# A recurrence with a routed feed-forward layer: twelve slots fixed after five of eight blocks, and the routing one step later

## The chip, the core and the metric

The kernel runs on one core of one Trainium2 chip. The metric is the device time of one execution in microseconds (us), as the median of several runs. The engines are TensorE (PE; PEld is its weight load), VectorE (DVE), ScalarE (ACT), GpSimd (POOL) and SyncE (SP, which issues most of the plain DMAs). Each has an instruction queue of its own, worked off in order; semaphores tie the queues together.

## What is computed

```python
def reference(x, W, gate_w, w1, w2):          # x: 16 x 256 x 128, float32
    x = x + gru(layernorm(x), W)              # W: 384 x 128
    x = x + ffn(layernorm(x), gate_w, w1, w2) # 8 experts, 128 -> 512 -> 128
    return x

def gru(x, W):
    f, i, hidden = split(x @ W.T, 3)
    log_f = -softplus(softplus(-f) - softplus(-i))   # forget and input, normalised
    log_i = -softplus(softplus(-i) - softplus(-f))
    # h_t = exp(log_f) * h_{t-1} + exp(log_i) * g(hidden), along 256 positions,
    # g(v) = v + 0.5 for v >= 0, sigmoid(v) below
    ...

def ffn(x, gate_w, w1, w2):
    e = argmax(x @ gate_w.T)                  # one expert for each of 4096 tokens
    return gelu(x @ w1[e]) @ w2[e]
```

The first half is a linear recurrence over 256 positions in 16 sequences. The second sends each of the 4096 tokens to one expert only.

## The kernel before

**Blocks.** The 4096 tokens are 8 blocks (`NB`) of 512 (`N`), each 4 tiles of 128. `STEPS` runs i from -5 to 8, and every engine's program is written as one loop over it, in which different blocks are at different stages. In step i: statistics of block i+5 (DVE L369, L373), normalisation of block i+4 (ACT L305), its transpose for i+3 (PE L523, copied by ACT L300 to `xnT`), the forget and input gates of i+3 (PE L548), the hidden gate of i+2 (PE L518), sigmoid and logarithm for i+1 (ACT L285, L295), `gg`, the minimum `sg` and the difference `nd` for i+1 (DVE L391, L405, L420), `F_` for i (ACT L290), `val` and the scan `h` for i (DVE L396, L400), the transpose of `h` (PE L530), the sum `row` (DVE L412), and the gate logits (PE L534, L537).

**Routing.** In the same step i, DVE turns block i's logits into a one-hot choice `O` and adds its counts to a running sum (L415 to L437). PE then makes each token's rank within its expert (RANK, L556 to L560), and DVE at the head of step i+1 the token's row in a table `rows_by_expert` in HBM (`sel` and `place`, L359, L364). POOL scatters the rows with four indirect DMAs per block (L240). Each expert owns a region of 4224 rows of this table. Logits and ranks lie in the bank of the hidden gate of the other of two `gates` tensors, so PE's hidden gate L518 waits for `ranks_used`, which `sel` raises. The conversion of `w1` into two bfloat16 halves (`split_w1`, L352 and L354, four chunks) is spread over DVE's steps 1 to 4.

**Slots.** The second half works on 39 slots (`NS`) of 128 rows, each belonging to one expert. Which rows a slot reads is known only from the counts of all 8 blocks: `n_ready` (PE L566), then 16 small DVE instructions (L444 to L461) write `fill_at` (where each region ends), `slot_at` (first row of each slot) and `slot_w` (its expert's weights). SP stores 8 filler tiles behind the regions' ends (L200) and, when these and all scatters have landed, loads the slots' rows `xg` in groups of 3 (L209). Three loops over `FFN_STEPS` then run the slots in a pipeline: statistics in groups (DVE L481, L490), `rstd` (POOL L264, L266), `xn` (DVE L473), transpose (PE L588), `xh` and `xl` (ACT L317, DVE L486), twelve up products (PE L582 to L584), GELU (ACT L313), down products (PE L596), the sum `yo` (DVE L469) and an indirect DMA of the result (POOL L258).

The order is written out by hand in these loops; no scheduler moves anything.

Of the kernel before, what the change touches and what calls it, by code (L numbers as in the profile page):

```python
# [5 lines left out]
def build_gru_and_routed_ffn(nc, x_in, W_in, gate_w_in, w1_in, w2_in, out):  # L6
# [12 lines left out]
    P = 128  # L19
# [10 lines left out]
    GROUP = 3  # L30
    NG = NS // GROUP
# [5 lines left out]
    LN_EPS, EPS, FLOOR = 1e-5, 1e-8, 1e-25  # L37
    assert REGION % P == 0 and (E - 1) * REGION // P < 256
# [6 lines left out]
    with ctx:  # L45
# [57 lines left out]
        place = sb("place", [P, 2, BT], i32)  # L103
        n_f = sb("n_f", [1, E])
# [7 lines left out]
        past_nt = sb("past_nt", [1, NS, E])  # L112
        e_of = sb("e_of", [1, NS])
        base = sb("base", [1, NS])
        in_e = sb("in_e", [1, NS])
        e_row = sb("e_row", [1, NS])
# [17 lines left out]
        gates = [ctx.enter_context(nc.psum_tensor(f"gates{k}", [P, 3, N], f32)) for k in range(2)]  # L134

        LG_X = [gates[k][:, 2, 0:BT * E] for k in range(2)]
        LG_H = [gates[k][:, 2, BT * E:2 * BT * E] for k in range(2)]
        RANK = [gates[k][:, 2, 2 * BT * E:3 * BT * E] for k in range(2)]
        PU = [gates[0][:, k, :] for k in range(3)]
        PY = [gates[1][:, k, 0:D] for k in range(3)]  # L140
        PX = [T1[:, 0:P], T2[:, 0:P]]
# [5 lines left out]
        lg_x_ready lg_ready route onehot ranks_used run_done rank_ready place_done w1h_done w1l_done  # L147
        n_ready fillers_ready slots_ready fillers_stored stats2 aggr2 ve2_done rstd2_done norm2 xg_turned
# [12 lines left out]
        def is_block(b):  # L161
            return 0 <= b < NB
# [8 lines left out]
        FFN_STEPS = range(-6, NS + 4)  # L171

# [7 lines left out]
        def _(sp):  # L180
# [16 lines left out]

            sp.wait_ge(s["fillers_ready"], 1)
# [3 lines left out]
            next_rows = places(slot_at[0:1, 0:GROUP])  # L202
# [3 lines left out]

            for g in range(NG):
# [8 lines left out]
        def _(pool):  # L216
# [10 lines left out]
            pool.iota(region_part[:], [[REGION // P, E]], base=0, channel_multiplier=0, allow_small_or_imprecise_dtypes=True)  # L227
            pool.iota(slot_no[:], [[1, NS]], base=0, channel_multiplier=0, allow_small_or_imprecise_dtypes=True)
# [13 lines left out]

            for i in STEPS:
                if is_block(b := i - 1):
# [9 lines left out]
            for n in FFN_STEPS:  # L254
# [5 lines left out]
                if (n + 6) % GROUP == 0 and is_slot(n + 6):  # L260
                    g = (n + 6) // GROUP
                    c = slice(g * GROUP, (g + 1) * GROUP)
                    wait(pool, "aggr2", g + 1)
                    pool.tensor_tensor(ve2[:, c], mv2[:, c, 1], ln_eps[:, 0:GROUP], ALU.add).then_inc(s["ve2_done"], 1)  # L264
                    wait(pool, "ve2_done", g + 1)
                    pool.tensor_tensor(rstd2[:, c], ve2[:, c], neg_half[:, 0:GROUP], ALU.pow).then_inc(s["rstd2_done"], 1)  # L266
# [5 lines left out]
        def _(act):  # L272
# [6 lines left out]
            for i in STEPS:  # L279
                if is_block(b := i + 1):  # L280
# [4 lines left out]
                    act.activation(sg[:, q], gates[q][:], ACT.Sigmoid).then_inc(s["sig_done"], 1)  # L285
# [5 lines left out]
                if is_block(b := i + 1):  # L291
# [3 lines left out]
                    act.activation(sg[:, q, 0:2], sg[:, q, 0:2], ACT.Ln, bias=floor[:, 0:1]).then_inc(s["ln_done"], 1)  # L295
# [25 lines left out]
        def _(dve):  # L321
            dve.memset(ones[:], 1.0)
            dve.memset(floor[:], FLOOR)
            dve.memset(scan_ones[:], 1.0)
            dve.memset(O[:, 0, BT], 0.0).then_inc(s["dve_consts"], 1)
# [29 lines left out]

            for i in STEPS:
                if is_block(a := i - 1):
                    wait(dve, "rank_ready", a + 1)
# [267 lines left out]
```

## Time and profile before

| | |
|---|---|
| median of 3 runs | 198.93 us (198.75 to 199.09) |
| the profiled execution | 198.62 us, of which the span is 196.9 us |
| PE, DVE, POOL, ACT busy | 143.0 (73%), 116.0 (59%), 100.9 (51%), 92.5 us (47%) |
| mean granted TensorE clock | 0.82 of full speed |

Times in the rows are microseconds from the start of the span. In the page's line of slices each digit is a fortieth of the span (4.92 us); the clock's digits are tenths of full speed, so 9 is the upper level of 2.4 GHz and 5 the lower of 1.2 GHz. A matmul's duration in the rows holds a pipelined end, so that matmuls overlap.

### The profile page before, as it was taken

The numbers are of one execution on the slowest core, as the hardware profiler recorded it, in microseconds if no ns is written. First come the engines' busy times: TensorE is split into PE (matmuls) and PEld (weight loads), VectorE is DVE, ScalarE is ACT, GpSimd is POOL, SyncE is SP. The second block draws the span as 40 slices with busy tenths as digits, with TensorE's granted clock in tenths as the row PEclk, the third lists the DMA queues.
The fourth block names the chain that finished last, engine by engine and source line by source line (L and its number), as shares of the span: only waits on it lengthen the run. The fifth ranks groups of instructions, "written<-read, shape, count | busy, mean of one in ns | idle before, by whom it ended". The sixth has DMA issues, their size and how long they took to land. (4 is left out here: it accounts for less than half of the span.)

```text
span 196.9 us, 3957 instructions
## 1 busy us (share of the span) xinstructions
PE 143.0 (73%) x1142; PEld 113.4 (58%) x1142; DVE 116.0 (59%) x429; ACT 92.5 (47%) x162; POOL 100.9 (51%) x130
## 2 busy tenths in 40 slices
PE   7986696796976795182700069999999999999900
PEld 2542272744644534082600059999999999999900
DVE  2904788959889998947380265665555655653200
ACT  2359999877485956803000024434444344334200
POOL 3532204807554747434351032777777777777530
PEclk9999799558589969655555557999999999999995
DMA  5999900101000001010123333445211111111000
GB/s 151 255 364 293 254 4 13 44 2 40 13 29 27 30 27 42 27 40 13 40 68 94 81 84 82 111 108 131 65 35 37 32 43 40 36 35 47 19 0 0
DMA packets 15779, 14.06 MB, mean 71 GB/s; under 512 B 2172, under 2 KB 12679, under 8 KB 15760
## 3 DMA queue, kind: packets, MB, share of 16 engines
q1 hardware_dynamic: 13488, 9.60, 17.8%
q0 software_dynamic: 2272, 4.22, 6.8%
q8 instruction: 11, 0.18, 0.4%
q14 instruction: 8, 0.07, 0.1%
HBM read 9.07 MB, written 5.20 MB: 72 GB/s over the span
## 5 line engine op out<-in xcount | busy, mean ns | idle before, releaser
L240 POOL DMA_INDIRECT rows_by_expert<-row,place x32 | 35.7, 1114 | 41.0 <-DVE place L364 33.7
L258 POOL DMA_INDIRECT out_dram<-yo,xg x39 | 38.4, 986 | 12.1 <-issue 9.6
L313 ACT ACTIVATE hid<-gates 128x512 f32<-128x512 f32 x39 | 23.3, 597 | 40.0 <-PE gates L584 40.0
L596 PE MATMUL gates<-w,hid 128*128 x312 | 41.7, 278 | 0.0
L596 PEld LDWEIGHTS gates<-w,hid 128*128 128x128 f32 x312 | 38.2, 194 | 0.0
L582 PE MATMUL gates<-xh,w1h 128*128 128x128 bf16 x156 | 31.6, 228 | 0.6 <-DVE xl L486 0.6
L583 PE MATMUL gates<-xl,w1h 128*128 128x128 bf16 x156 | 31.3, 226 | 0.0
L584 PE MATMUL gates<-xh,w1l 128*128 128x128 bf16 x156 | 31.3, 226 | 0.0
L486 DVE TENSOR_TENSOR xl<-T,xh 128x128 bf16<-128x128 f32 x39 | 11.4, 291 | 28.9 <-ACT xh L317 28.8
L548 PE MATMUL gates<-xnT,WT 128*128 128x512 f32 x32 | 22.2, 832 | 4.3 <-ACT xnT L300 4.3
L588 PE MATMUL T<-ident,xn 128*128 128x128 f32 x39 | 11.4, 297 | 15.3 <-DVE xn L473 15.3
L317 ACT ACTIVATE xh<-T 128x128 bf16<-128x128 f32 x39 | 10.6, 272 | 24.3 <-PE T L588 24.3
L582 PEld LDWEIGHTS gates<-xh,w1h 128*128 x156 | 15.8, 101 | 3.6 <-issue 1.1
L530 PE MATMUL T<-ident,h 128*128 128x128 f32 x32 | 6.4, 336 | 13.4 <-DVE h L400 13.3
L583 PEld LDWEIGHTS gates<-xl,w1h 128*128 x156 | 15.9, 102 | 0.4
L473 DVE TENSOR_SCALAR xn<-xg,mv,rstd 128x128 f32<-128x128 f32 x39 | 14.6, 377 | 2.1 <-POOL rstd L266 2.1
L584 PEld LDWEIGHTS gates<-xh,w1l 128*128 x156 | 15.8, 101 | 0.0
L588 PEld LDWEIGHTS T<-ident,xn 128*128 128x128 f32 x39 | 5.8, 149 | 15.4 <-issue 15.4
L481 DVE BATCH_NORM_STATS2 st<-xg 128x6 f32<-128x128 f32 x39 | 8.7, 279 | 8.4 <-DMA xg<-rows_by_expert 8.4
L469 DVE TENSOR_TENSOR yo<-gates,xg 128x128 f32<-128x128 f32 x39 | 11.0, 283 | 4.1 <-PE gates L596 4.1
L548 PEld LDWEIGHTS gates<-xnT,WT 128*128 128x128 f32 x32 | 7.1, 244 | 10.8 <-issue 5.7
L530 PEld LDWEIGHTS T<-ident,h 128*128 128x128 f32 x32 | 4.2, 169 | 15.4 <-issue 15.0
(103 smaller groups left out, 265.6 us busy)
## 6 DMA issues: line engine op xcount, KB each, us to landing
xg<-rows_by_expert SPq DMA_DIRECT2D x39, 64.5 KB, 1.9
x<-in_L_attn_x_t_dram SPq DMA_DIRECT2D x8, 256.0 KB, 6.4
w<-in_L_ffn_w_dram SPq DMA_DIRECT2D x1, 2048.0 KB, 11.3
out_dram<-yo,xg POOLq DMA_INDIRECT x39, 2.3
rows_by_expert<-filler SPq DMA_DIRECT2D x8, 64.5 KB, 3.4
rows_by_expert<-row,place POOLq DMA_INDIRECT x32, 2.4
W_nat<-in_L_attn_W_dram SPq DMA_DIRECT2D x1, 192.0 KB, 3.4
gw_nat<-in_L_ffn_gate_w_dram SPq DMA_DIRECT2D x1, 4.0 KB
```

Source lines behind the costliest of these rows:

```text
L240: pool.indirect_dma_start(rows, bass.IndirectOffsetOnAxis(place[:, b % 2, t:t + 1], 0), row[:, b * BT + t, :], None, bounds_check=last_row ...
L258: pool.indirect_dma_start(out_rows, bass.IndirectOffsetOnAxis(xg[n - 4][:, D:D + 1].bitcast(i32), 0), yo[r][:], None, bounds_check=last_to ...
L313: act.activation(hid[:, n % 3], PU[n % 3], ACT.Gelu).then_inc(s["gelu_done"], 1)
L469: dve.tensor_tensor(yo[m % RING][:], PY[m % 3], xg[m][:, 0:D], ALU.add).then_inc(s["y_done"], 1)
L473: dve.tensor_scalar(xn2[:, m % 3], xg[m][:, 0:D], mv2[:, m, 0:1], rstd2[:, m:m + 1], ALU.subtract, ALU.mult).then_inc(s["norm2"], 1)
L486: dve.tensor_tensor(xl[:, m % 3], PX[m % 2], xh[:, m % 3], ALU.subtract).then_inc(s["xl_done"], 1)
L548: pe.matmul(gates[q][:, g, :], WT[:, g, :], xnT[:, b % XT], start=True, stop=True)
L582: pe.matmul(o, hi, xh[:, n % 3], start=True, stop=False)
L583: pe.matmul(o, hi, xl[:, n % 3], start=False, stop=False)
L584: ins = pe.matmul(o, lo, xh[:, n % 3], start=False, stop=True)
L588: pe.transpose(PX[m % 2], xn2[:, m % 3], ident[:]).then_inc(s["xg_turned"], 1)
L596: ins = pe.matmul(PY[m % 3], hid[:, m % 3, c * P:(c + 1) * P], w2[:, bass.ds(w + c * D, D)], start=(c == 0), stop=(c == FC - 1))
```

## The change

The logits, ranks and counts get a bank of their own, `LG`. The two `gates` tensors of three banks become one of five: the hidden gate has the middle bank for all blocks, and the pair of forget and input gates alternates between the two banks on either side. PE's hidden gate for block b therefore waits for the `gg` of block b-1.

On DVE the sum `row` and the routing of block i-1 open step i, and `sel` and `place` follow the scan of block i; the statistics of block i+5 close the step. The conversion of `w1` moves from steps 1 to 4 to step -1, two chunks on either side of the first gate work.

After five blocks (`EARLY_BLOCKS`) at least twelve full tiles of rows exist, whatever the tokens choose. DVE plans twelve slots from the counts at that point (`tiles_of_counts`, `plan_early`, in step 5), SP loads their rows as soon as the scatters of five blocks have landed, and the first slots' statistics, norms and transposes, and the up products of slot 0, stand in steps 7 and 8 around the last routing. The remaining 27 slots are planned from all counts: `plan_late_a` after the last `place`, `plan_late_b` inside the first round of the slots' loop. Some PE waits in front of the slots (`place_done`, `w1l_done`) are dropped or moved, since others imply them.

```diff
-        gates = [ctx.enter_context(nc.psum_tensor(f"gates{k}", [P, 3, N], f32)) for k in range(2)]
+        gates = ctx.enter_context(nc.psum_tensor("gates", [P, 5, N], f32))
+        LG = ctx.enter_context(nc.psum_tensor("LG", [P, 512], f32))
+        GATES = [gates[:, 0:3, :], gates[:, 2:5, :]]
+        HIDDEN = gates[:, 2, :]
...
@@ SP
+            sp.wait_ge(s["early_ready"], 1)
+            next_rows = places(slot_at[0:1, 0:GROUP])
+            for q in range(2):
+                sp.wait_ge(rows_scattered[q], 16 * BT * ((EARLY_BLOCKS + 1 - q) // 2))
+            for g in range(EARLY // GROUP):
...
             sp.wait_ge(s["fillers_ready"], 1)
...
@@ POOL
             for i in STEPS:
+                if i == NB - 1:
+                    rstd_of_slots(0)
+                if i == NB:
+                    rstd_of_slots(1)
                 if is_block(b := i - 1):
                     wait(pool, "place_done", b + 1)
@@ DVE
+            def plan_early():
+                after(dve.tensor_scalar(hop[:], nt[:], -float(P), float(REGION), ALU.mult, ALU.add))
+                walk(0, EARLY)
+                after(dve.tensor_scalar(early_cs[:, 1:E + 1], cs[:], float(EARLY), None, ALU.min))
+                dve.tensor_tensor(slot_at[:, 0:EARLY], hops[:, 0:EARLY], slot_rows[:, 0:EARLY], ALU.add).then_inc(s["early_ready"], 1)
+                after(dve.tensor_tensor(taken[:, 0:E], early_cs[:, 1:E + 1], early_cs[:, 0:E], ALU.subtract))
...
             for i in STEPS:
+                if i == NB:
+                    norm_of_slot(1)
+                    stats_of_slots(1)
+                    rest_of_slot(0)
+                    aggregates_of_slots(1)
+                if is_block(a := i - 1):
+                    wait(dve, "lg_x_ready", a + 1)
...
+                if i == NB - 1:
+                    stats_of_slots(0)
+                    aggregates_of_slots(0)
+                if i == NB:
+                    norm_of_slot(2)
+                    rest_of_slot(1)
+                if i == -1:
+                    dve.wait_ge(s["w1_loaded"], 16)
+                    split_w1((0, 1))
...
+                    if a == EARLY_BLOCKS - 1:
+                        tiles_of_counts(0, nt)
...
+                if i == -1:
+                    split_w1((2, 3))
+                if i == EARLY_BLOCKS:
+                    plan_early()
+            plan_late_a()
+            for n in range(0, NS + 4):
...
+                if n == 0:
+                    plan_late_b()
@@ PE
                 if is_block(b := i + 2):
-                    wait(pe, "g_done", b - 1)
-                    wait(pe, "ranks_used", b - 2)
-                    pe.matmul(gates[q][:, 2, :], WT[:, 2, :], xnT[:, b % XT], start=True, stop=True)
+                    wait(pe, "sig_done", b)
+                    wait(pe, "g_done", b)
+                    pe.matmul(HIDDEN, WT[:, 2, :], xnT[:, b % XT], start=True, stop=True)
...
+                if i == NB - 1:
+                    turn_slot(0)
+                    wait(pe, "x2_done", NB)
+                    turn_slot(1)
+                    load_channels(0)
+                    pe.wait_ge(s["w1l_done"], 4)
+                    up_of_slot(0)
+                    turn_slot(2)
...
-            pe.wait_ge(s["place_done"], NB)
-            pe.wait_ge(s["slots_ready"], 1)
```

DVE's queue from the last scan to the first slot's statistics, in the kernel before (`O`, `sel`, `place`: the last block's choice, rank and row; `slot_at`: the plan; `st<-xg`: a group's statistics):

```order
L433 TENSOR_TENSOR O<-pref,bestp 128x32 [waits route]
L437 TENSOR_REDUCE O<-O 128x8 [waits run_done,onehot]
L359 TENSOR_TENSOR sel<-gates,O 128x32 [waits rank_ready]
L364 TENSOR_REDUCE place<-sel 128x4 [waits rows_scattered1,ranks_used]
L444 COPY n_f<-T 1x8 [waits n_ready]
...
L461 TENSOR_SCALAR slot_at<-at_f,fill_f 1x39 [waits route]
L481 BN_STATS st<-xg 128x6 [waits rows_loaded0]
```

The same place in the changed kernel:

```order
L489 TENSOR_TENSOR O<-pref,bestp 128x32 [waits route]
L493 TENSOR_REDUCE O<-O 128x8 [waits run_done,onehot]
L447 TENSOR_SCALAR xn<-xg,mv,rstd 128x128 [waits rstd2_done]
L452 TENSOR_TENSOR xl<-T,xh 128x128 [waits xh_done]
L537 TENSOR_TENSOR sel<-LG,O 128x32 [waits n_ready,rank_ready]
L541 TENSOR_REDUCE place<-sel 128x4 [waits rows_scattered1,ranks_used]
L398 COPY n_f<-LG 1x8
...
L430 TENSOR_SCALAR slot_at<-at_f,fill_f 1x27 [waits route]
L447 TENSOR_SCALAR xn<-xg,mv,rstd 128x128 [waits xg_turned,rstd2_done]
L452 TENSOR_TENSOR xl<-T,xh 128x128 [waits up_done,xh_done]
```

Statistics, norms and remainders of slots 0 to 2 now stand before and between the last routing's instructions, and the plan of the later slots stands before the norm of slot 4.

PE's queue around the last logits, in the kernel before:

```order
L537 MATMUL gates<-gwT,xnT 128x8 x4
L556 MATMUL gates<-O,before 128x32 [waits run_done,onehot]
L557 MATMUL gates<-O,ones 128x32
L558 MATMUL gates<-region_part,ones 128x32
L560 MATMUL gates<-O,ones 128x24
```

and in the changed kernel:

```order
L662 MATMUL LG<-gwT,xnT 128x8 x4
L599 MATMUL T<-ident,xn 128x128 [waits norm2]
L599 MATMUL T<-ident,xn 128x128 [waits norm2,x2_done]
L592 TENSOR_LOAD slot_w [waits early_ready]
L607 ISA [waits xl_done,w1l_done]
...
L599 MATMUL T<-ident,xn 128x128 [waits norm2]
L628 MATMUL LG<-O,before 128x32 [waits run_done,onehot]
```

Three slot transposes and the up products of slot 0 stand between the last logits and the last ranks. Slot 1's up products follow the counts, and the first down products stand behind the transpose of slot 4.

## Rows read from the trace of the kernel before

**Rows 1.** The page, busy tenths and granted clock in 40 slices.

```profile
PEclk9999799558589969655555557999999999999995
```

**Rows 2.** Timeline of PE: start us, us, engine, line, op, out<-in [idle before].

```profile
115.72 0.28 PE L582 MATMUL gates<-xh,w1h 128*128 128x128 bf16 x1 [0.61 <-DVE xl L486]
...
120.17 1.31 PE L596 MATMUL gates<-w,hid 128*128 x8
```

**Rows 3.** Timeline of DVE, last routing to first statistics of a slot.

```profile
97.07 0.19 DVE L415 TENSOR_TENSOR lg_h<-gates,rstd 128x32 f32<-128x32 f32 x1 [2.53 <-PE gates L537]
...
99.25 0.19 DVE L364 TENSOR_REDUCE place<-sel 128x4 int32<-128x32 f32 x1
...
99.79 0.16 DVE L447 CAST fill_at<-fill_f 1x8 int32<-1x8 f32 x1
...
100.25 0.16 DVE L450 TENSOR_TENSOR_SCAN cs<-scan_ones,nt 1x8 f32<-1x8 f32 x1
...
102.96 0.28 DVE L461 TENSOR_SCALAR slot_at<-at_f,fill_f 1x39 int32<-1x39 f32 x1
111.65 0.68 DVE L481 BATCH_NORM_STATS2 st<-xg 128x6 f32<-128x128 f32 x3 [8.42 <-DMA xg<-rows_by_expert]
```

**Rows 4.** Timeline of POOL and of SP's queue, last scatter and loads of slots.

```profile
103.54 0.97 POOL L240 DMA_INDIRECT rows_by_expert<-row,place  x1 [0.30 <-issue]
...
108.34 16.57 SPq L209 DMA_DIRECT2D xg<-rows_by_expert  x22
```

**Rows 5.** Windows, one per block step: us and length, busy of each engine, granted clock, DMA.

```profile
23.85:32.88 9.03, 8.22 (x43) 4.96 (x42) 7.88 (x25) 8.95 (x12) 0.90 (x2) 0.93 0.04 12
32.88:45.20 12.32, 9.59 (x36) 6.55 (x35) 9.58 (x30) 10.02 (x13) 6.54 (x7) 0.60 0.08 23
45.20:55.32 10.12, 8.18 (x36) 5.15 (x35) 8.33 (x22) 6.30 (x10) 5.69 (x6) 0.67 0.08 26
55.32:64.12 8.80, 6.23 (x36) 4.07 (x37) 8.35 (x20) 6.12 (x9) 5.11 (x4) 0.97 0.10 31
64.12:72.94 8.82, 7.25 (x36) 4.18 (x37) 8.36 (x21) 6.30 (x7) 5.14 (x4) 0.81 0.10 32
72.94:80.77 7.83, 3.73 (x28) 2.76 (x28) 6.61 (x18) 5.79 (x6) 4.06 (x4) 0.93 0.11 35
80.77:90.60 9.83, 4.63 (x26) 4.48 (x26) 6.71 (x18) 4.35 (x5) 4.06 (x4) 0.50 0.08 27
```

**Rows 6.** Timeline of DVE: first gate work, statistics, one chunk of w1.

```profile
17.27 0.66 DVE L391 SCALAR_TENSOR_TENSOR gg<-gates,sg 128x512 f32<-128x512 f32 x1
...
31.69 0.86 DVE L369 BATCH_NORM_STATS2 st<-x 128x6 f32<-128x128 f32 x4
...
67.74 0.68 DVE L352 CAST w1h<-w 128x1024 bf16<-128x1024 f32 x1
68.46 1.23 DVE L354 TENSOR_TENSOR w1l<-w,w1h 128x1024 bf16<-128x1024 f32 x1
```

**Rows 7.** Timeline of SP's queue: the issue of w1.

```profile
3.84 0.51 SPq L192 DMA_DIRECT2D w<-in_L_ffn_w_dram  x1
```

**Rows 8.** DMA issues by line: the load of w1, with us to landing.

```profile
w<-in_L_ffn_w_dram SPq DMA_DIRECT2D x1, 2048.0 KB, 11.3
```

**Rows 9.** Timeline of DVE: scans and the first instruction that needs the logits.

```profile
74.25 1.27 DVE L400 TENSOR_TENSOR_SCAN h<-F_,val 128x256 f32<-128x256 f32 x2
...
78.02 0.19 DVE L415 TENSOR_TENSOR lg_h<-gates,rstd 128x32 f32<-128x32 f32 x1 [0.79 <-PE gates L537]
...
82.08 1.27 DVE L400 TENSOR_TENSOR_SCAN h<-F_,val 128x256 f32<-128x256 f32 x2
...
87.84 0.19 DVE L415 TENSOR_TENSOR lg_h<-gates,rstd 128x32 f32<-128x32 f32 x1 [2.53 <-PE gates L537]
```

**Rows 10.** Timeline of PE: the gates' products at the lower clock.

```profile
44.01 1.89 PE L518 MATMUL gates<-xnT,WT 128*128 128x512 f32 x2 [0.37 <-DVE sel L359]
...
51.05 3.76 PE L548 MATMUL gates<-xnT,WT 128*128 128x512 f32 x4
```

More of the change, by code:

```diff
@@ L30, in build_gru_and_routed_ffn @@
     GROUP = 3
+    EARLY, EARLY_BLOCKS = 12, 5
     NG = NS // GROUP
@@ L103, in build_gru_and_routed_ffn @@
         place = sb("place", [P, 2, BT], i32)
+        slot_rows = sb("slot_rows", [1, NS])
+        taken = sb("taken", [1, E + 1])
+        early_cs = sb("early_cs", [1, E + 1])
+        tiles_all = sb("tiles_all", [1, E])
+        hop = sb("hop", [1, E])
+        first_row = sb("first_row", [1, 1])
         n_f = sb("n_f", [1, E])
@@ L205, in _ @@
                 sp.wait_ge(rows_scattered[q], 16 * NT // 2)
-            for g in range(NG):
+            for g in range(EARLY // GROUP, NG):
                 for m, at in enumerate(next_rows):
@@ L259, in _ @@
                                             None, bounds_check=last_token, oob_is_err=False).then_inc(scattered[r], 16)
[L260 to L266, printed above, removed]
+                if n >= 0 and n % GROUP == 0 and is_slot(n + 6):
+                    rstd_of_slots(n // GROUP + 2)
             for r in range(RING):
@@ L324, in _ @@
             dve.memset(scan_ones[:], 1.0)
+            dve.memset(taken[:], 0.0)
+            dve.memset(early_cs[:], 0.0)
             dve.memset(O[:, 0, BT], 0.0).then_inc(s["dve_consts"], 1)
@@ new lines, in stats_of_slots, with aggregates_of_slots @@
+            def stats_of_slots(g):
+                dve.wait_ge(rows_loaded[g], 16 * GROUP)
+                for m in range(g * GROUP, (g + 1) * GROUP):
+                    ins = dve.bn_stats(st2[:, m], xg[m][:, 0:D])
+                ins.then_inc(s["stats2"], 1)
+            def aggregates_of_slots(g):
+                dve.wait_ge(s["stats2"], g + 1)
+                for m in range(g * GROUP, (g + 1) * GROUP):
+                    ins = dve.bn_aggr(mv2[:, m], st2[:, m])
+                ins.then_inc(s["aggr2"], 1)
@@ new lines, in stats_of_block @@
+            def stats_of_block(b):
+                wait(dve, x_loaded[b], 16)
+                wait(dve, "ve_done", b - 1)
+                for t in range(BT):
+                    ins = dve.bn_stats(st[:, b % 2, t], x[:, b * BT + t])
+                ins.then_inc(s["stats"], 1)
+                wait(dve, "stats", 2 * b + 1)
+                for t in range(BT):
+                    ins = dve.bn_aggr(mv[:, b % 2, t], st[:, b % 2, t])
+                ins.then_inc(s["stats"], 1)
+            for i in STEPS:
+                if is_block(b := i - 1):
@@ new lines, in _ @@
+                if is_block(a := i - 1):
+                    wait(dve, "rank_ready", a + 1)
+                    if a == EARLY_BLOCKS - 1:
+                        dve.wait_ge(s["early_counts"], 1)
+                    if a == NB - 1:
+                        dve.wait_ge(s["n_ready"], 1)
+                    dve.tensor_tensor(sel[:], RANK.rearrange("p (t e) -> p t e", t=BT), O[:, a, 0:BT], ALU.mult).then_inc(s["ranks_used"], 1)
+                    wait(dve, "ranks_used", a + 1)
+                    wait(dve, rows_scattered[a % 2], 16 * BT * (a // 2))
+                    with nc.allow_low_precision("whole numbers below 2**24"):
+                        dve.tensor_reduce(place[:, a % 2], sel[:], AX.X, ALU.add).then_inc(s["place_done"], 1)
+                    if a == EARLY_BLOCKS - 1:
+                        tiles_of_counts(0, nt)
```

331 lines of the change are left out of this document (168 added, 163 removed).

## The prediction

> **What bounds the kernel now.** I read the page's line of slices first: the granted clock is at the lower level in two stretches of the block steps and from about the 17th to the 24th slice, and at the upper one nearly throughout the slots [rows 1]. The timelines of DVE and PE around the seam came next. The last `place` is written at 99.44, the first up product of a slot starts at 115.72 [rows 2, 3]. In between stand the plan (to 103.24), the landing of the last scatter, whose issue ends at 104.51 while SP's first load starts only at 108.34, then 3.31 us until DVE has three slots' rows, then statistics, norm, transpose and split [rows 3, 4]. No large engine works in those 16.3 us. After them PE runs without a gap worth naming, so the slots are bound by PE; ahead of them the windows by step show DVE busy for 8.33 to 8.36 us in steps of 8.80, 8.82 and 10.12, with PE at 6.2 to 8.2 [rows 5]. So the block steps are bound by DVE where the clock is up, and by DVE waiting for PE where it is down. The time is the block steps, plus the seam, plus the slots.
>
> **The mark.** The first down product starts at 120.17 in the kernel before [rows 2]. From there on both kernels have the same work in the same order (slot 3's up products are next on PE, POOL's and DVE's loops are unchanged but for slot numbers). So the forecast is 198.62 less what this mark moves forward, corrected for the clock behind it.
>
> **The start of the blocks.** DVE's step -1 gets two chunks of `w1` ahead of `gg` of block 0. One chunk is 0.68 and 1.23, 1.9 us with its overlap [rows 6]. `w1` is issued at 3.84 and landed 11.3 later, at 15.1 [rows 7, 8]. DVE sits idle there until x of block 4 comes, so the two chunks run 15.1 to 18.9, and `gg` of block 0 starts 1.7 us later than its 17.27 [rows 6]. The minimum behind it waited for ScalarE's logarithm until 19.45 anyway, so this costs nothing on DVE. If `w1` landed a microsecond later it would cost one. The other two chunks (3.7 us) and the statistics (1.2) then stand ahead of `gg` of block 1, where DVE had 1.3 us of waiting and one set of statistics: that `gg` moves from 23.85 to about 26.2. The later PE hidden gate (it now waits for `gg` of the block before) is inside the same 2.3 us.
>
> **A block step.** The step from 55.32 to 64.12 ran at a clock of 0.97 with no long wait; without its chunk it is 8.80 - 1.86 = 6.94 [rows 5, 6]. In it `nd` lay between the first two instructions of the routing chain, which it no longer does: +0.1, so 7.05. Statistics add 1.19 (31.69 to the next `gg` at 32.88) in steps 0 to 2 [rows 5, 6], where the kernel before also had them. From `gg` of block 1 at 26.2: step 0 without `sel` and `place` 7.8, two at 8.24, two at 7.05, which puts `gg` of block 6 at 64.6. Step 5 adds five tiny instructions and the early plan: the plan before took 3.79 us from `fill_at`'s neighbour at 99.45 to 103.24 over 39 slots [rows 3]; with 12 slots the four long ones fall from 0.47 to about 0.25, which with the extra `hop`, `early_cs` and `taken` makes 2.1, plus 0.8 for the counts: 2.9. So `gg` of block 7 stands at 74.5, against 80.77. All of this is on the path, since DVE is the bound.
>
> **The early rows.** The last early scatter belongs to block 4, whose `place` is written near 67.4. Before, SP's loads started 8.9 us behind the last `place` (99.44 to 108.34) and a group's rows were there 3.3 later [rows 3, 4]: 79.6 here. DVE wants them in step 7 behind the routing of block 6, at 83. Hidden, with 3 us to spare, and SP's twelve loads are issued long before it is needed for the fillers. POOL's two short `rstd` stand ahead of scatters whose `place` comes later, so they cost nothing.
>
> **The seam.** PE has no gate products left there and I expect the lower clock, as in the window from 80.77 (0.50) [rows 5]. The wait from the scan's end to the first logits instruction is then 87.84 - 83.35 = 4.5 us instead of 78.02 - 75.52 = 2.5 [rows 9]; between them DVE now has `place`, the minimum, `nd` and `row`, 2.7 us. Step 6: scan ends at 76.9, logits of block 6 at 81.4. Step 7: routing to 83.3, three slots' statistics to 84.3, scan of block 7 to 86.2, its logits at 90.8. PE then transposes slots 0 and 1; ScalarE and DVE give `xl` of slot 0 at 91.8; the last routing runs 92.0 to 93.9, under it slot 0's up products (1.3 at the lower clock). Norm 2 and rest 1 to 94.4, ranks and counts on PE to 94.9, `place` 95.4. DVE goes on with the counts (1.0), norm 3, statistics and rest 2 (1.5) and the late plan with 27 slots (2.9), and reaches the norm of slot 4 at 100.75. PE has slots 1 and 2's up products behind it by then and waits: the transpose of slot 4 stands ahead of the first down product. Mark: 101.4, or 18.8 us earlier.
>
> **The late rows.** `place` of block 7 at 95.4 plus 8.9 gives loads at 104.3 and rows at 107.6. DVE's first look at them is in the round of slot 6, which with slots 3 to 5 on PE at about 1.7 each, some at the lower clock, comes near 109. Two microseconds to spare; a later arrival costs one for one.
>
> **The clock.** Before, the upper level came about 4.6 us after the first up product, as the mark was reached [rows 1, 2]. Now PE pauses before the mark, and the flow starts anew there. At worst it runs 4.6 us at half speed, 2.3 lost; at best the products of slots 0 to 2 have raised the clock: 0. I take 1.5. In steps 0 to 6 a fall of the clock costs wherever the logits come later than DVE's 2.7 us: 4.5 - 2.7 = 1.8 per step hit. The kernel before was low in parts of three of its seven steps [rows 5]; PE has denser work now, but the mixture is not one I can place. One step hit: 1.9.
>
> **Sum.** 18.8 - 1.5 - 1.9 = 15.4. 198.62 - 15.4 = 183.2 by the profiled execution; the median shown is 0.3 above it, so 183.5. The likeliest case's own range is 181 to 186: from no step hit and a clock that is up, 180.1 + 0.3, to two more steps hit.
>
> **Rivals.** *Low clock through most block steps.* The hidden gate now follows `gg` on PE and starts late; in a low step PE owes pair 3.76, hidden 1.89, transposes, logits 4.5 and ranks, about 11.4 us against DVE's 7.05 or 8.24 [rows 9, 10]. Two such steps cost 3.2 + 4.3, so the time is about 188 with the one hit already counted replaced. For it: the windows at 0.60 and 0.67 lasted 12.32 and 10.12 [rows 5]. Against it: at 8 us a step PE's 6.5 us of work at the upper level leave only short pauses, and 0.97 was granted with less. The Trainium skill ("TensorE: Matmul & The Clock Gate", HAM oscillation) says that a wait in every tile can throttle PE again each time, so that each tile starts cold. By that rule every step would be a cold one here; the windows at 0.93 and 0.97 speak against it.
> *Slower than before.* The same mechanism in all five steps with gate products: 3 x 3.2 + 2 x 4.35 = 18.3, and 1.9 in each of the next two, 22.1 in all. Against 17.3 won by the rest that makes 203.4 + 0.3 = 204. It turns the sign from the fourth such step on.
> *The late rows come late.* If fillers, scatters and register reads on SP add up to 4 us more than before, DVE stands in the round of slot 6 and everything behind it: 185.5 to 186.
> *The early rows come late, or the twelve slots don't start.* If SP's loads of the early slots miss step 7, DVE's wait there delays the last scan, and the seam is 3 to 5 us longer: 188. The 3 us to spare speak against it.
>
> **Chances.** Forecast 0.62, several low steps 0.15, late rows 0.10, early rows 0.06, low clock throughout 0.04, the rest (faster than 180.5) 0.03. From 180 to 188.5 I leave out less than 2 in 10. Within 0.2%, which is what the measurement of this kernel can tell from no change, lies only a narrow piece between the last two mechanisms: 0.02. Faster 0.94, slower 0.04.
>
> **What would show it.** In the changed profile: `gg` of block 1 near 26 and of block 7 near 74.5; no wait of DVE for `rows_loaded` in steps 7 and 8; the first down product near 101.5 and no idle PE after it; the up products of slots 0 to 2 under the last routing and plan. A PEclk of 5 in the slices from 26 to 60 us with DVE waiting for the logits would show the rival; DVE waiting for `xg` after the mark, the late rows. A `gg` of block 1 well after 26 would break the first term, and a mark later than 105 the forecast.

## The result, and the profile after

| | median of 4 runs, us | lowest to highest |
|---|---|---|
| before | 199.01 | 198.75 to 202.24 |
| after | 180.78 | 180.22 to 185.82 |

The ratio of after to before is 0.9078, with a 95% interval from 0.9033 to 0.9123; by the medians the kernel is 18.2 us faster. The ratio leaves out the longest execution of each kernel, 202.24 and 185.82 us (in the latter the mean granted clock was 0.816, in the others of the kernel after 0.860 to 0.877). The forecast was 183.5 in a range from 180.0 to 188.5. The profiled execution took 180.22 us, its span is 178.4 (before: 198.62 and 196.9), so the spans differ by 18.5.

The page's rows of slices (each 4.46 us; busy tenths, and the clock in tenths) of the kernel after:

```profile
PE   7995528695959975072778599999999999999700
DVE  2937799999999999987757555656465646452200
PEclk9999999999997898555555589999999999999985
```

Against [rows 1] the low clock of the block steps is reduced to a trace in the 13th to 16th slice. From the 17th to the 23rd it is down, as before in its seam, but PE now has work there: only the 17th slice is empty.

The windows of the kernel after, from each block's `gg` to the next, block 1 first. Columns: stretch and length, busy us (and instructions) of PE, PEld, DVE, ACT and POOL, the granted clock, DMA share, GB/s:

```profile
26.43:34.23 7.80, 5.73 (x32) 3.72 (x33) 7.46 (x26) 7.24 (x11) 2.41 (x4) 1.00 0.00 0
34.23:42.37 8.14, 6.05 (x41) 3.95 (x42) 7.76 (x26) 7.66 (x11) 4.03 (x4) 1.00 0.09 27
42.37:50.51 8.14, 5.97 (x41) 3.87 (x40) 7.76 (x27) 7.32 (x11) 5.40 (x7) 1.00 0.10 32
50.51:57.47 6.96, 5.94 (x36) 3.98 (x35) 6.62 (x18) 6.16 (x10) 4.36 (x6) 0.91 0.09 30
57.47:64.44 6.97, 6.97 (x43) 4.32 (x42) 6.63 (x19) 6.61 (x8) 4.06 (x4) 0.85 0.12 38
64.44:74.24 9.80, 4.01 (x34) 2.89 (x32) 9.08 (x33) 7.92 (x7) 4.86 (x5) 0.78 0.14 43
74.24:83.95 9.71, 4.83 (x32) 4.59 (x31) 7.61 (x24) 2.12 (x3) 4.06 (x4) 0.50 0.44 109
```

In the first five DVE is idle for 0.34 to 0.38 us a step. These are gaps between its own instructions. No step waits for PE. In [rows 5] the windows at 0.60 and 0.67 had lasted 12.32 and 10.12. The last window is the first of the seam, and there DVE is busy for 7.61 of 9.71.

The timeline of DVE after (start in us, busy time, engine, line and operation; in brackets the wait ahead of it and its releaser). These rows answer to [rows 3] and [rows 6]:

```profile
14.30 0.69 DVE L390 CAST w1h<-w 128x1024 bf16<-128x1024 f32 x1 [3.81 <-DMA w<-in_L_ffn_w_dram]
18.04 0.68 DVE L520 SCALAR_TENSOR_TENSOR gg<-gates,sg 128x512 f32<-128x512 f32 x1
26.43 0.66 DVE L520 SCALAR_TENSOR_TENSOR gg<-gates,sg 128x512 f32<-128x512 f32 x1
74.24 0.68 DVE L520 SCALAR_TENSOR_TENSOR gg<-gates,sg 128x512 f32<-128x512 f32 x1
81.31 0.19 DVE L477 TENSOR_TENSOR lg_h<-LG,rstd 128x32 f32<-128x32 f32 x1 [1.73 <-PE LG L662]
91.02 0.29 DVE L452 TENSOR_TENSOR xl<-T,xh 128x128 bf16<-128x128 f32 x1 [2.29 <-ACT xh L353]
94.50 0.19 DVE L541 TENSOR_REDUCE place<-sel 128x4 int32<-128x32 f32 x1
99.44 0.23 DVE L430 TENSOR_SCALAR slot_at<-at_f,fill_f 1x27 int32<-1x27 f32 x1
99.59 0.48 DVE L447 TENSOR_SCALAR xn<-xg,mv,rstd 128x128 f32<-128x128 f32 x1
108.69 0.67 DVE L435 BATCH_NORM_STATS2 st<-xg 128x6 f32<-128x128 f32 x3
```

The last `place` comes 4.75 us earlier than before (94.50 against 99.25). But the norm of slot 4, which was queued far behind `place` and a landing, now starts 5.1 us behind it, with no wait of its own; and the first late group is asked for at 108.69 without a bracket: its rows were there. How long they had been there shows in the group's three loads, issued from 103.85 to 104.92 (line of the source view for that stretch, then the time from issue to landing):

```profile
L239 SPq DMA_DIRECT2D xg<-rows_by_expert x3: 333/348/355, 103.8 to 104.9; - x3
DMA to landing us min/median/max: 1.7/1.8/1.9
```

The last of them had landed by 106.8 at the latest, 1.9 us before DVE asked.

PE and SP's queue after, around the mark (answering to [rows 2] and [rows 4]):

```profile
91.55 0.29 PE L607 MATMUL gates<-xh,w1h 128*128 128x128 bf16 x1 [0.67 <-DVE xl L452]
100.13 0.47 PE L599 MATMUL T<-ident,xn 128*128 128x128 f32 x1 [1.89 <-DVE xn L447]
100.39 1.92 PE L695 MATMUL gates<-w,hid 128*128 x8
103.59 1.24 PE L695 MATMUL gates<-w,hid 128*128 x8
...
73.88 8.18 SPq L224 DMA_DIRECT2D xg<-rows_by_expert  x12
103.85 21.30 SPq L239 DMA_DIRECT2D xg<-rows_by_expert  x27
```

Ahead of these loads SP waits for the scatters and for the filler stores (what waited and for what: us in total, times, longest):

```profile
SPq L224 <- DMA rows_by_expert<-row,place: 0.9, 1, 0.9
SPq L235 <- DMA rows_by_expert<-row,place: 1.5, 1, 1.5
SPq L239 <- DMA rows_by_expert<-filler: 0.5, 1, 0.5
```

The early loads wait last for the scatters, the late ones for the fillers, 0.5 us beyond the scatters.

The mark stands at 100.39 instead of 120.17, 19.8 earlier. Behind it the kernel takes 178.4 - 100.39 = 78.0 us instead of 196.9 - 120.17 = 76.7, so 1.3 are given back: the first down products still run at the lower level (1.92 for eight), the next at the upper (1.24). 19.8 - 1.3 = 18.5 is the whole difference of the spans.

### The profile page after: what moved, and what is told of

Read it like the earlier page. It is cut to its first block and busy times, and to the rows that moved or that the text cites. A ratio compares the mean times of both kernels' runs of the same rounds, so it can differ in the third digit from the quotient of the medians.

```text
span 178.4 us, 3988 instructions
## 1 busy us (share of the span) xinstructions
PE 136.3 (76%) x1143; PEld 109.2 (61%) x1143; DVE 118.0 (66%) x448; ACT 92.4 (52%) x162; POOL 97.4 (55%) x131
## 3 DMA queue, kind: packets, MB, share of 16 engines
q1 hardware_dynamic: 13488, 9.60, 19.8%
## 5 line engine op out<-in xcount | busy, mean ns | idle before, releaser
L270 POOL DMA_INDIRECT rows_by_expert<-row,place x32 | 32.3, 1010 | 26.6 <-DVE place L541 19.3
L608 PE MATMUL gates<-xl,w1h 128*128 128x128 bf16 x156 | 31.8, 229 | 0.0
L695 PE MATMUL gates<-w,hid 128*128 x208 | 28.8, 285 | 0.0
L695 PEld LDWEIGHTS gates<-w,hid 128*128 128x128 f32 x208 | 26.4, 199 | 0.0
L643 PE MATMUL gates<-xnT,WT 128*128 128x512 f32 x16 | 9.3, 665 | 8.2 <-DVE gg L520 8.2
L291 POOL TENSOR_TENSOR ve<-mv,ln_eps 128x4 f32<-128x4 f32 x8 | 1.6, 206 | 22.9 <-DVE mv L462 22.9
L695 PE MATMUL LG<-w,hid 128*128 x104 | 13.8, 276 | 0.0
L695 PEld LDWEIGHTS LG<-w,hid 128*128 128x128 f32 x104 | 12.7, 193 | 0.0
L278 POOL TENSOR_TENSOR rstd<-ve,neg_half 128x3 f32<-128x3 f32 x13 | 11.8, 911 | 1.0
L321 ACT ACTIVATE sg<-gates 128x1536 f32<-128x1536 f32 x8 | 11.5, 1436 | 0.0
## 6 DMA issues: line engine op xcount, KB each, us to landing
xg<-rows_by_expert SPq DMA_DIRECT2D x39, 64.5 KB, 1.9
w<-in_L_ffn_w_dram SPq DMA_DIRECT2D x1, 2048.0 KB, 10.4
rows_by_expert<-filler SPq DMA_DIRECT2D x8, 64.5 KB, 3.1
```

What stands on the lines that cost most here:

```text
L270: pool.indirect_dma_start(rows, bass.IndirectOffsetOnAxis(place[:, b % 2, t:t + 1], 0), row[:, b * BT + t, :], None, bounds_check=last_row ...
L321: act.activation(sg[:, q], GATES[q], ACT.Sigmoid).then_inc(s["sig_done"], 1)
L608: pe.matmul(o, hi, xl[:, n % 3], start=False, stop=False)
L695: ins = pe.matmul(PY[m % 3], hid[:, m % 3, c * P:(c + 1) * P], w2[:, bass.ds(w + c * D, D)], start=(c == 0), stop=(c == FC - 1))
```

## The experiments

Each kernel ran beside the kernel before on the same chip. Its medians there were 200.66, 200.6 and 200.48 in the three groups of runs (single executions from 196.0 to 203.3), so medians of different groups can be set side by side to about a microsecond. The comparison of the result was a fourth group, in which the kernel before took 199.01. The unchanged kernel after was run again in the third group: 181.81 (180.23 to 184.83), ratio 0.9131, from 0.9051 to 0.9211.

| kernel | median, us | `gg` of block 1 | `gg` of block 7 | mark |
|---|---|---|---|---|
| after | 180.78; 181.81 | 26.43; 27.48 | 74.24; 78.28 | 100.39; 104.43 |
| `w1` late again | 187.21 | 25.09 | 80.93 | 107.07 |
| no early slots | 189.82 | 26.55 | 71.50 | 110.79 |
| new order alone | 196.84 | 24.88 | 79.77 | 118.77 |
| before, `w1` first | 203.4 | 27.50 | 82.81 | 121.89 |
| nine early slots | 184.99 | 26.73 | 76.46 | 102.63 |
| late plan one round later | 180.65 | 25.93 | 75.64 | 99.64 |
| ones-products in the seam | 179.02 | 26.08 | 74.81 | 98.33 |
| the last two together | 175.45; 174.72 | 26.36; 26.53 | 76.38; 74.33 | 96.54; 94.51 |
| both, and ten more products | 177.58 | 27.54 | 79.82 | 100.04 |

A single execution was profiled of each kernel, and the three right columns are of that one: where the start of that execution ran a microsecond late, all three are later.

Theory: three independent gains, a chunk of `w1` less per step, no waiting for logits in the step, and a seam filled by slots whose rows are there. Rival: the change's parts don't add up, or one of them carries it all.

**`w1` split late again (e1).** The kernel after, with the chunks where the kernel before had them:

```diff
-                if i == -1:
-                    dve.wait_ge(s["w1_loaded"], 16)
-                    split_w1((0, 1))
...
-                if i == -1:
-                    split_w1((2, 3))
+                if i in (1, 2, 3, 4):
+                    dve.wait_ge(s["w1_loaded"], 16)
+                    split_w1((i - 1,))
```

> The changed kernel with the four w1 chunks back in DVE's steps 1 to 4. Theory (DVE bounds the block steps, so each chunk there is paid in full): gg of block 1 returns from 26.4 to about 23.9, four chunks of 1.86 add 7.4, so gg of block 7 stands at 74.2 - 2.5 + 7.4 = 79.2 and the time is about 5 us over the changed kernel, 185.2. Rival (the clock: longer steps mean more PE idle time and low stretches, whose waits for logits come on top): 187 to 190, with DVE waiting for logits in steps 1 to 5. Rival (the chunks fill waits of DVE): within 1 us of the changed kernel.

Measured 187.21 (186.09 to 188.74), ratio to before 0.9441, from 0.9289 to 0.9593. The window of step 1:

```profile
33.41:43.41 10.00, 7.54 (x41) 5.04 (x42) 9.59 (x29) 9.64 (x13) 5.80 (x6) 0.83 0.10 29
```

Each of the four steps is longer by 1.85 to 1.94 (10.00, 10.00, 8.90, 8.82 against 8.14, 8.14, 6.96, 6.97). Together that is 7.5, a chunk's full price each time, as my sum had it, and DVE is idle for hardly longer than in the kernel after (0.38 to 0.41 us a step against 0.34 to 0.38). `gg` of block 1 came only 1.3 earlier, not the 2.5 that I expected. DVE at the two `gg`, and ScalarE's first sigmoid here, in the kernel after and in the kernel before:

```profile
18.23 0.69 DVE L517 SCALAR_TENSOR_TENSOR gg<-gates,sg 128x512 f32<-128x512 f32 x1 [7.94 <-ACT sg L321]
...
25.09 0.69 DVE L517 SCALAR_TENSOR_TENSOR gg<-gates,sg 128x512 f32<-128x512 f32 x1 [1.26 <-ACT sg L321]
...
16.77 1.43 ACT L321 ACTIVATE sg<-gates 128x1536 f32<-128x1536 f32 x1
...
15.72 1.43 ACT L321 ACTIVATE sg<-gates 128x1536 f32<-128x1536 f32 x1
...
15.52 1.43 ACT L285 ACTIVATE sg<-gates 128x1536 f32<-128x1536 f32 x1
```

No chunk stands ahead of that sigmoid, and it started 1.05 later in this execution than in the kernel after. Counted from it, `gg` of block 1 comes 8.32 later here, 8.33 in the kernel before and 10.71 in the kernel after: the chunks at the start cost 2.4, as booked, and the new order costs nothing there. The first two lie in DVE's wait of 7.94 us for the most part.

The time lies in the range of the rival (187 to 190), but not for its reason: DVE waits for the logits once, for 1.7 us in the seam, as in the kernel after. What puts it above the theory's 185.2 is the later start, step 0 (8.32, 0.5 more) and the part behind the mark (79.1, 1.1 more).

**No early slots (e2).** The kernel after with all 39 slots planned behind the last routing, and SP's and PE's early parts left out:

```diff
-    EARLY, EARLY_BLOCKS = 12, 5
+    EARLY, EARLY_BLOCKS = 0, 99
...
+            plan_late_b()
+            stats_of_slots(0)
+            aggregates_of_slots(0)
+            norm_of_slot(0)
...
```

> The changed kernel without early slots: all 39 slots are planned from all counts after the last routing, and the slots start as in the kernel before; block steps, LG bank and w1 are as changed. Theory (early slots fill the seam): without the early plan gg of block 7 comes 2.9 earlier, at 71.4, the last place near 89.4, SP's loads 8.9 later and the first up product at about 105.7, the first down product near 110: 9 to 10 us later than the changed kernel's 100.4, so a time of 188 to 190, still 9 to 10 under the kernel before. Rival (the block steps' new order is worth little and the early slots nearly all): 194 or more. Rival (order of the steps is worth nearly all): 183 or less.

Measured 189.82 (189.43 to 191.9), ratio 0.9614, from 0.9474 to 0.9753. Its DVE around the seam (the mark, on PE, is at 110.79):

```profile
89.14 0.19 DVE L518 TENSOR_REDUCE place<-sel 128x4 int32<-128x32 f32 x1
102.01 0.68 DVE L423 BATCH_NORM_STATS2 st<-xg 128x6 f32<-128x128 f32 x3 [8.60 <-DMA xg<-rows_by_expert]
```

Without early slots the last `place` is even earlier, by 5.4 us, since nothing of the plan and the slots stands ahead of it. The empty 8.60 us and what follows them lose all of that and 10.4 us at the mark. Eight to nine microseconds belong to the early slots.

**The new order alone (e8).** Both edits above together. What is left of the change is the logits' own bank, the routing one step later, the hidden bank and the order in the step.

> No early slots and the w1 chunks in steps 1 to 4: against the kernel before only the LG bank, the single hidden bank and the order of the steps (routing one step later) are changed. The w1 move alone on the kernel before gained nothing (203.4 against 200.7 there), the two together 10. Theory (the new order takes DVE's waits for logits and ranks out; only then is a chunk paid in full): against the kernel without early slots (189.8) it is slower by the 7.5 us of the four chunks less 1 to 2 us at the start, 195 to 197, so that the order alone is worth 3 to 5. Rival (the two add up, order alone is worth all 10): 190. Rival (the order alone is worth nothing): 200.

Measured 196.84 (195.47 to 198.22), 3.8 under the kernel before by the medians. The two profiled executions differ by 1.2 only (197.41 and 198.62), and the kernel before ran from 196.0 to 202.8 beside it, so this is a rough value. The mechanism is in the waits: between `gg` of block 1 and of block 7 DVE waits for logits and ranks for 1.8 us, against 5.4 in the kernel before.

**The kernel before with `w1` first (e3).**

```diff
+                if i == -1:
+                    dve.wait_ge(s["w1_loaded"], 16)
+                    split_w1((0, 1))
...
-                if i in (1, 2, 3, 4):
-                    dve.wait_ge(s["w1_loaded"], 16)
-                    split_w1((i - 1,))
+                if i == -1:
+                    split_w1((2, 3))
```

> The kernel before with only the w1 chunks moved to step -1, two ahead of the statistics of block 4 and two at the step's end. Theory (chunks in a step bound by DVE are paid in full): 7.4 saved in steps 1 to 4, 2.5 lost at the start, 5 us under the kernel before, 194. Rival (in the old order DVE waits for logits and ranks of the same step, and the chunk partly covered that wait; the waits come back): 196 to 198, with longer waits of DVE for PE than the 7.0 and 3.8 us of before.

Measured 203.4 (201.03 to 204.58), ratio 1.0284, from 1.0134 to 1.0434: slower than before. DVE's waits for the logits, whose last part is computed in the same step (who waited for what: us in total, times, longest), in the kernel before:

```profile
DVE lg_h L415 <- PE gates L537: 7.0, 5, 2.5
```

and in this experiment, with its windows of steps 0, 1 and 5:

```profile
DVE lg_h L417 <- PE gates L539: 12.5, 8, 2.5
...
27.50:38.12 10.62, 7.62 (x32) 4.80 (x33) 7.75 (x27) 10.53 (x13) 2.00 (x3) 0.71 0.00 0
38.12:49.21 11.09, 9.26 (x38) 5.56 (x37) 7.75 (x27) 7.52 (x11) 5.84 (x7) 0.66 0.08 26
...
73.27:82.81 9.54, 5.43 (x28) 4.47 (x28) 6.62 (x18) 5.80 (x6) 4.07 (x4) 0.66 0.10 30
```

DVE has 7.75 us of work in a step of 11.09. Between `gg` of block 1 and of block 7 the four chunks' 7.4 us are gone, and yet this stretch is only 1.6 shorter (55.31 against 56.92): DVE's waits for logits and ranks in it rose from 5.4 to 11.4. The start, 3.65 later at `gg` of block 1, is paid on top.

Of the 6.0 us of new waits 2.1 stand in the four steps that lost their chunk. There the chunk had covered the wait for the logits, which is 0.79 in three of them at a clock of 0.84 to 1.00. That is the rival's mechanism. The other 3.8 stand in steps 0 and 5, which never had a chunk; their clock was 0.71 and 0.66, where the kernel before had 0.93 twice [rows 5]. Whether the move brought that about or this one execution did is not shown. All four executions of this kernel, from 201.03, are longer than the median of the kernel before.

So the parts don't add up. By the medians the order alone is worth 3.8 us, the move of `w1` alone costs 2.8, and both together are worth 200.6 - 189.82 = 10.8: 9.8 more than the sum of the two, far beyond the microsecond or two by which these medians are uncertain. The early slots add 8.0 to that (189.82 to 181.81), and 9.6 with `w1` late (196.84 to 187.21).

**Nine early slots (e5).** `EARLY` is 9 instead of 12 in the kernel after.

> The changed kernel with nine early slots instead of twelve. The rows of the first late group land at about 107.2 whatever their number (fillers and last scatter), and DVE asks for this group one round of three slots earlier, in the round of slot 3 at 102.8. Theory (twelve is just enough, nine too few): DVE waits 4.4 us for xg there, and the time grows by 3 to 4.4 over the changed kernel, since up to two slots are already normed; 184 to 185. Rival (the slots' pipeline hides it): within 1 us.

Measured 184.99 (183.71 to 186.24). The first late group of the kernel:

```profile
110.20 0.68 DVE L435 BATCH_NORM_STATS2 st<-xg 128x6 f32<-128x128 f32 x3 [5.08 <-DMA xg<-rows_by_expert]
```

Three slots fewer give 5.08 us of waiting for late rows. Nine don't cover the landing of the late rows; twelve do, by the 1.9 us of the kernel after.

**The late plan one round later (e4).** `if n == 0: plan_late_b()` becomes `if n == 1:`. The norm of slot 4 then doesn't stand behind the plan.

> The changed kernel with the late plan one round later, behind the norm of slot 4 and the remainder of slot 3. Theory (PE's wait of 1.9 us ahead of the first down product is DVE's late plan alone): the first down product comes at about 98.2 instead of 100.4, and the time falls by 1.5 to 2.2. Rival (the late rows follow the plan, or the round of slot 6 is now early for rows that land at 107.2 as before): DVE waits there and the gain is under 1.

Measured 180.65 (179.3 to 182.81), ratio 0.9073, from 0.8923 to 0.9224: by the medians 0.1 to 1.2 under the kernel after, which is no clear change.

```profile
110.33 0.68 DVE L435 BATCH_NORM_STATS2 st<-xg 128x6 f32<-128x128 f32 x3 [2.40 <-DMA xg<-rows_by_expert]
```

The mark came 24.00 us behind `gg` of block 7 instead of 26.15, so the 2.15 are there. The late rows then miss their date by 2.40, and behind the mark this execution takes 1.6 more than the kernel after (79.6 against 78.0). Counted from `gg` of block 7, SP's first late load is issued at 29.75 (29.61 in the kernel after), the late group is asked for at 32.29 instead of 34.45, and its rows are there at 34.69. That is 4.94 behind the first load. In the kernel after it was at most 3.0, and 3.0 to 3.5 in the other runs in which DVE waited for these rows. With 3.0 to 3.5 DVE would have waited 0.5 to 1.0 us here (estimated from these figures); the rest is a slow landing in this one execution. So the rival's mechanism is there, since the 1.9 us to spare are used up by asking 2.2 earlier, but how much of the seam's gain it takes back is less than this profile shows.

**Products that keep the clock up (e6).** PE multiplies ones into a bank whose content is overwritten, behind the ranks and behind the logits of the last steps, 36 products in all:

```diff
+                if i in (6, 7):
+                    keep_warm(T2, {6: 6, 7: 8}[i])
...
+                if i in (5, 6):
+                    wait(pe, "xT_sb", NB)
+                    keep_warm(T2, {5: 16, 6: 6}[i])
```

> The changed kernel with 36 bfloat16 products of ones into T2, results unused, in PE's idle time: 16 behind block 5's logits, 6 behind block 5's ranks, 6 behind block 6's logits, 8 behind block 6's ranks. Theory (PE's lower clock lengthens the logits of blocks 6 and 7, for which DVE waits 1.7, and 0.7 plus 2.3, and it costs 1.3 behind the mark): clock 1.00 from 70 to 95, the waits gone but for 0.3, first down product 4.4 earlier at 96, and the slots begin at the upper level: 5 to 5.5 us less, 175 to 176. Rival (products delay PE's queue or do not raise the clock): 0 to 2 us either way. Rival (late rows become the wait, since the slots start sooner but fillers and scatters follow the last place just as before): place is 4.4 earlier too, so this shows only up to 1 us, as DVE waiting for xg.

Measured 179.02 (177.17 to 180.65), 1.8 to 2.8 under the kernel after. The logits of block 6 on PE, and the windows around them:

```profile
78.81 1.69 PE L664 MATMUL LG<-gwT,xnT 128*128 128x8 f32 x8
...
76.00:78.00 2.00, 0.77 (x6) 0.49 (x5) 1.93 (x6) 0.00 (x0) 0.03 (x1) 1.00 0.38 86
78.00:80.00 2.00, 2.00 (x17) 2.00 (x15) 1.97 (x3) 0.42 (x1) 1.70 (x2) 0.75 0.45 113
80.00:82.00 2.00, 2.00 (x7) 0.91 (x7) 1.41 (x8) 1.50 (x2) 1.38 (x3) 0.50 0.62 132
```

The clock fell all the same, after a pause of PE (busy for 0.77 of 2.00 us) but in a stretch in which it is recorded as busy for 2.00 of 2.00. The mark comes 23.52 behind `gg` of block 7, 2.6 nearer instead of the 4.4 expected.

**Both edits together (e7), and again in the third group (e11).**

> Both at once: the products of the run with warm clock and the late plan one round later. The later plan alone brought the first down product 2.2 us closer to gg of block 7 (24.0 instead of 26.2), and 2.4 us of waiting for xg in the round of slot 6. Theory (rows land 12.7 us behind the last place, and this chain bounds now): DVE waits for xg 3 to 4 us, and the time is that of the warm kernel within 1 us. Rival (both gains stand): 2 us under it.

> The kernel with 36 products and the later plan, against the changed kernel on the same chip. Theory: 175 to 176.5, 5 us under the changed kernel: 3 from logits at the upper clock, 2 from the plan behind slot 4's norm. Rival (the 5 us lay between chips): under 3.

Measured 175.45 (174.74 to 176.53) and 174.72 (174.29 to 177.18), the second with a ratio of 0.8809 to the kernel before, from 0.8747 to 0.8872. Here the clock stayed up through the logits of block 6. In the second run:

```profile
86.00:88.00 2.00, 1.23 (x11) 0.93 (x11) 1.32 (x9) 0.45 (x2) 1.56 (x2) 0.78 0.20 66
94.00:96.00 2.00, 2.00 (x13) 2.00 (x12) 1.86 (x7) 0.77 (x2) 1.70 (x2) 0.50 0.66 196
...
94.51 1.91 PE L700 MATMUL gates<-w,hid 128*128 x8
103.71 0.68 DVE L435 BATCH_NORM_STATS2 st<-xg 128x6 f32<-128x128 f32 x3 [1.02 <-DMA xg<-rows_by_expert]
```

It falls at about 87, not at 79 as in e6, and the mark is 20.16 and 20.18 behind `gg` of block 7, 6.0 nearer than in the kernel after. On the same chip the kernel after took 181.81, so this version is 7.1 us (3.9%) below it and the fastest found. I had expected the pair to bring no more than one of them, since the late rows would bind. They bind for 1.02 us only. `place` of block 7 came 3.8 nearer to `gg` of block 7 and the late loads 3.5 nearer, so DVE asks 2.3 us behind the first late load, much as in e4 (2.5), and the rows landed within 3.3 us of it, not 4.9.

**The products carried on to the mark (e9).** Ten more, around slots 0 and 1 and ahead of the first down product.

```diff
+                    keep_warm(gates[:, 4, :], 3)
...
+                    keep_warm(gates[:, 4, :], 3)
...
+                if n == 1:
+                    keep_warm(gates[:, 4, :], 4)
```

> That kernel with ten more products, 3, 3 and 4, into a free gates bank in PE's pauses around slots 0 and 1. Its clock fell at 89.6 and rose only at about 99.3, so slots 0 to 2 and the first two down products ran at the lower level. Theory (the pauses let it fall): the clock stays up or rises sooner, the up products of slots 0 to 2 take 0.65 instead of 1.3 us, the mark comes 1 us sooner and 1 to 1.3 us behind it are saved: 173.5 to 174.5. Rival (it falls anyway, since the logits before it are narrow products, and rises at the same place): within 0.5 us of the kernel without them. Rival (slots that start sooner only wait for the late rows): DVE's wait for xg grows by what is won.

Measured 177.58 (174.58 to 180.63), ratio 0.886, from 0.8759 to 0.896, an interval that overlaps that of the pair alone.

```profile
98.00:100.00 2.00, 1.40 (x14) 0.96 (x15) 1.93 (x15) 0.28 (x1) 1.39 (x3) 1.00 0.25 79
100.04 1.10 PE L704 MATMUL gates<-w,hid 128*128 x8
109.74 0.49 DVE L435 BATCH_NORM_STATS2 st<-xg 128x6 f32<-128x128 f32 x2 [1.97 <-DMA xg<-rows_by_expert]
```

The clock is at the upper level at the mark and the down products take 1.10 instead of 1.91. Nothing is won: the mark is still 20.22 behind `gg` of block 7, since DVE is busy for 1.93 of 2.00 us ahead of it, and behind it DVE waits 1.97 for the late rows.

**The kernel after again (e10).**

> The changed kernel unaltered, beside the next two on one chip. Theory: 180 to 182, first down product between 100 and 102 and no DVE wait for xg. It gives the base for the kernels with warm products; between earlier executions of one kernel the time moved by up to 1 us with the clock and with the landing of w1.

Its profile is of an execution at 184.83, above its median of 181.81. It shows what the spread of one kernel consists of; three of its windows:

```profile
27.48:37.00 9.52, 8.71 (x29) 6.57 (x30) 7.54 (x25) 7.98 (x11) 2.42 (x4) 0.50 0.00 0
37.00:45.47 8.47, 8.47 (x44) 4.97 (x42) 7.87 (x26) 5.42 (x10) 4.35 (x5) 0.75 0.08 25
53.61:61.50 7.89, 7.25 (x40) 5.18 (x39) 6.71 (x18) 7.31 (x11) 5.08 (x7) 0.78 0.11 35
```

These steps were 7.80, 8.14 and 6.96 us in the other execution, where the clock was 1.00, 1.00 and 0.91; here they are 1.72, 0.33 and 0.93 longer. With a start later by 1.05, `gg` of block 7 came 4.0 later. The cost from there to the mark is the same in both (26.15).

## Why the prediction was right

The time is 2.7 under the forecast by medians, inside the outer range and just outside the likeliest case's own range of 181 to 186. The ends of that inner range don't follow from its terms: with no step hit and the clock up, the sum is 198.62 - 18.8 + 0.3 = 180.1 (the text adds the 0.3 twice and then writes 181), and with two more steps hit 183.5 + 3.6 = 187.1. By its own terms the measured 180.78 lies inside. The rival with several low steps is off by one as well: 183.5 - 1.9 + 7.5 is 189.1, not about 188.

- **The mark as the measure.** It holds: 18.5 of the spans are 19.8 at the mark less 1.3 behind it. I had 18.8 less 1.5.
- **The start.** `w1` landed 0.8 earlier than taken, and `gg` of block 1 is at 26.43 against my 26.2. Counted from ScalarE's first sigmoid, the chunks put it off by 2.4 (e1), against my 2.3, and the later hidden gate costs nothing there, as I had it.
- **The steps.** Forecast 7.8, 8.24, 8.24, 7.05, 7.05; measured 7.80, 8.14, 8.14, 6.96, 6.97. The working, one DVE-bound step of [rows 5] less its chunk, was right, and e1 shows the chunk at its full price in four steps. Not in my working, and shown by e3 and e8: this price is only paid back in the new order. In the old one the same removal made the kernel slower by 2.8. I never priced the order by itself, and by the medians it alone is worth about 3.8.
- **Step 5 and the early plan.** `gg` of block 7 at 74.24, forecast 74.5.
- **The early rows.** SP's loads start at 73.88, 6.6 behind the `place` of block 4, written at 67.33, not 8.9 as behind the last `place` before, where SP waits for the fillers too. No DVE wait for `xg` stands in steps 7 and 8. e2 puts the early slots at 8.0 to 9, and e5 shows twelve to be the least, in groups of three, that covers the late rows.
- **The seam.** The logits' wait at the lower clock, forecast 4.5 - 2.7 = 1.8, was 1.73. In the last routing I had too little: 0.71 for `row` and 2.29 for `xl`. Still `xl` of slot 0 came at 91.02 (91.8), the last `place` was written at 94.69 (95.4), the late plan took its 2.9, and the mark came 1.0 before the 101.4 of the forecast.
- **The late rows.** Loads from 103.85 (forecast 104.3), rows there by 106.8 (107.6), wanted at 108.69 (109), no wait. The "two microseconds to spare" were 1.9; my own figures give 1.4. The wait behind `place` was 9.2 instead of 8.9, and its last part is for the fillers, which I had named only in a rival.
- **The clock behind the mark.** 1.3 against 1.5, and the direction for the reason given: the flow starts anew at 100.39 at the lower level.
- **One step hit by the clock, 1.9.** This term is the miss. The clock did fall once, from about 56 to 60 us, but under the gates' products, with the logits not late, so that it cost nothing in this execution. These 1.9, the 1.0 of the mark and the 0.2 behind it are 3.1 of span, and but for 0.1 outside the span they are what the profiled 180.22 is under my 183.2. It is no constant of the kernel: in e10's execution three steps were hit and cost 3.0 together, for the reason that I gave (DVE waits for the logits in each of them, 2.7 us in all). The profiled execution is the fastest of the ten of this kernel, which run from 180.2 to 185.8 with a median of 181.2, so a part of the 3.0 is luck in the clock and not an error of the mechanism.
- **The rivals.** Low clock through most steps didn't come: with 5.7 to 7.0 us of busy PE in steps of 7 to 8 the granted clock was 1.00 to 0.85, and at 1.00 throughout in three of the five. The Trainium skill ("TensorE: Matmul & The Clock Gate", HAM oscillation) has each tile start cold in a kernel where PE waits longer for each tile's data than it computes on it. None of these five steps has that, so my "every step would be a cold one here" took the rule further than the page does, and these steps don't test it. Single steps were low in spite of it: e10's first, at 0.50.

## What to carry to other kernels

Fill the gap between two phases with what earlier data already decides: counts after five of eight blocks are a lower bound of the final ones, so the first slots can be fixed and their rows fetched while the last routing still runs. Work that is moved out of a loop pays only if its engine doesn't wait in its place; reorder the loop first, then move it, and price the two apart. When the start of a phase is brought forward, look at its second input at once: twelve early slots cover the landing of the late rows by 1.9 us, nine miss it by 5.1, and when two edits brought the mark 6 us nearer the late rows bound again, for 1.0. Alone these two edits won 0 to 1 and 2 to 3 us, together 5 to 7; a part of the surplus is the clock, which fell ahead of block 6's logits in e6's profile and not in the pair's.

## What the runs showed of the hardware

- The granted clock fell to 0.50 in e6 while PE was recorded as busy for 2.00 of 2.00 us, in fp32 logits of 8 columns that follow products of ones. In e7 and e11, with the same instructions up to there and a pause of the same kind (PE busy for 0.89 of 2.00 us, in e7), it didn't. What decides between the two is open; no run here varies only that.
- The way from `place` to SP's first load of the rows took 6.6 us in the middle of the kernel (after, block 4), where the scatters are what SP waits for last, and 8.9 (before) and 9.2 (after) behind the last block, where eight filler stores run beside them and are waited for as well.
- Three loads of 64.5 KB, issued within 1.1 us, had landed 3.0 us behind the first issue in the kernel after and 4.9 behind it in e4's execution.
- One kernel on one core and one chip spread from 180.23 to 184.83, and the kernel before from 196.0 to 203.3. In the two profiles of the kernel after 3.0 of the 4.7 between their spans are steps at a lower granted clock and 1.05 a later start.
